# A graph attention layer on eight cores: layer-norm statistics moved one chunk closer to their use, activation passes moved behind the weights' exponential, adjacency loaded in half-size groups

## The chip, the cores and the metric

The kernel runs on the 8 cores of one Trainium2 chip. Each core computes 1,024 of the 8,192 output rows and talks to no other core. The metric is the device time in microseconds of the slowest core. Engines are named as the profile names them: PE (matrix engine; PEld its weight loads), DVE (vector), ACT (scalar), POOL (GpSimd, which also issues the adjacency loads), SP (which issues the loads of x).

## What is computed

The reference, cut to what matters (x is 8192 x 256, adj is 8192 x 8192 of 0 and 1 as int32):

```python
h = relu(layernorm(x))
# hyperbolic layer on h, curvature 1: per node only norms, the time component and
# two fixed matrices enter, so each node gets a scale r and a logit t = r * (h . v)
e = (h' @ a1) + (h' @ a2).T
att = softmax(where(adj > 0, e, -9e15), axis=1)     # row term cancels in the softmax
h_prime = att @ h'
out = x + expmap0(sigmoid(logmap0(proj(elu(h_prime)))))
```

Because the row term cancels, the weight of node j is exp(t_j) wherever adj is 1. The kernel forms, for its 1,024 columns, sum over j of (weight_j * scaled h_j) with a 0/1 mask, and a pair of 16-bit parts (high and low) of the scaled h keeps the precision.

## The kernel before

**Tiles and chunks.** The 8,192 nodes are 64 tiles of 128; eight tiles are a chunk (`CHUNKS`, c = 0 to 7). For every tile the matrix engine multiplies two parts (high, low) of the scaled h by a mask of 128 x 1024 and accumulates over all 64 tiles in PSUM (`tile_a`, lines 764 to 778): twelve matmuls a tile. Behind the last tile comes a tail (evictions, a 256-wide product, elu, sigmoid, norms, stores) that the change does not touch.

**Loads.** SP loads x chunk by chunk (`load_x`, line 346) into a ring of 48 tiles; from chunk 3 on it first waits until a certain adjacency group has landed (`X_AFTER`, line 46, waited for in line 353). POOL loads the adjacency of the core, int32 cast to bf16 on the way, in 16 groups of 4 tiles (`load_a`, line 396) into a ring of 40 tiles; the last group of the first 40 tiles must wait until the weights that sit in its slots are used (`joined`), and later groups wait until PE has used the old tiles (`used_a`).

**Work for a tile and who does it.**
- DVE `bn` (line 882): mean and variance of x, one instruction a tile; `mean_sums` (line 887): one small instruction a chunk that gives the biases of the relus.
- ACT `relu` (line 475): relu of the centred x with its row sum; `square` (line 481): row sum of squares.
- DVE `product` (line 909): h . v, one a tile, needs the tile's relu.
- ACT `high` (line 486): scaled h in fp16; DVE `low` (line 1069): the remainder, needs `high`.
- DVE `mask` (line 918): adjacency > 0 times a power of two.

**Work for a chunk.** DVE `chain(c)` (line 939) computes the scale and the weight of the chunk's 128 x 8 nodes in some fifteen small steps, each dependent on the one before. It waits for ACT's roots of the chunk (`roots_ready`, first step is the reciprocal in line 946), hands over to ACT for a square root (lines 505, 508), for a logarithm (line 513) and, once `tv` is ready (line 975), for the weights' exponential (`weigh`, line 518), and ends with `w_ready` (line 997), for which ACT's `high` of the chunk waits, and `inverse_ready` (line 999), for which POOL's `mean_parts` waits; PE waits for those (`parts_ready`). Between the steps `chain` calls a generator of fillers (`fillers(c)`, line 1072): first the 8 masks and 8 lows of chunk c-1, then for c from 2 on the 8 products of chunk c+1, then the 8 statistics of chunk c+2 and their `mean_sums`. `FIRST_OTHERS` (line 936) says how many fillers go ahead of the wait for the roots.

**Order on ACT** (line 541 on), iteration c: relus of chunk c+1 with the root, the logarithm of chunk c between them; `weigh(c)`; 6 squares of chunk c+1; the 8 `high` of chunk c with the other 2 squares between them; then `root_logs(c+1)` and `roots(c+1)` (lines 495, 500), which need all squares of chunk c+1.

**Order on POOL** (line 440 on), iteration c: `mean_parts(c)`, `variance(c+2)`, `sum_rest(c+1)`, then two adjacency groups where their turn has come (c = 2, 3, 4).

A slow path for very wide weights stands behind a flag on each engine; it does not run on these inputs. A power iteration for a bound (`BOUND_AT`, lines 748 and 1033) is threaded between the fillers.

Of the kernel before, what the change touches and what calls it, by code (L numbers as in the profile page):

```python
# [31 lines left out]
P = 128  # L32
DH = D // P
ROWS = N // CORES
TILES = N // P
# [5 lines left out]
HALF = 4  # L41
XRING = 48
RING = 40
GROUP = 4
GROUPS = TILES // GROUP
X_AFTER = {3: 1, 4: 3, 5: 5, 6: 7, 7: 9}
WEIGHT_TILES = 4
MEANS = 3
WA = ROWS + 4
# [49 lines left out]
def gnn_kernel(nc, x_nodes, x_rows, adj_a, w_gcn, weights, out):  # L99
    with ExitStack() as ctx:  # L100
# [193 lines left out]
            return x_nodes[a * P * D:b * P * D].rearrange("(p f) -> p f", p=P)  # L294

        def adj_group(q):
            size = GROUP * P * ROWS
            return adj_a[q * size:(q + 1) * size].rearrange("(p t i) -> p t i", p=P, t=GROUP)

        xrow_v = x_rows.rearrange("(k p) d -> p k d", p=P)  # L300
        out_v = out.rearrange("(k p) d -> p k d", p=P)
# [87 lines left out]
        @block.gpsimd  # L389
        def _(pool):  # L390
            pool.memset(ident[:, :], 0.0).then_inc(ident_cleared, 1)
            pool.wait_ge(ident_cleared, 1)
            pool.affine_select(out=ident[:, :], in_=ident[:, :], compare_op=ALU.not_equal, fill=1.0, base=0,
                               pattern=[[-1, P]], channel_multiplier=1).then_inc(ident_set, 1)

            def load_a(q):
                b = (q + 1) * GROUP
                after(pool, used_a, b - RING)
                if b == RING:
                    pool.wait_ge(joined, 2)  # L400
                slots = slice((b - GROUP) % RING, (b - 1) % RING + 1)
                pool.dma_start(ring[:, slots, 0:ROWS], adj_group(q)).then_inc(adj_loaded[q], 16)  # L402

            parting = Chain(pool, part_step)

            def variance(c):

                cs = slice(*CHUNKS[c])
                pool.wait_ge(v_stats, CHUNKS[c][1])
                pool.tensor_tensor(var[:, cs], st[:, cs, 1], st[:, cs, 4], ALU.subtract).then_inc(part_step, 1)  # L410
                parting.n += 1
                parting(pool.tensor_tensor(gr[:, cs], st[:, cs, 2], st[:, cs, 5], ALU.add))
                parting(pool.tensor_tensor(var[:, cs], var[:, cs], var[:, cs], ALU.mult))
                parting(pool.tensor_scalar(gr[:, cs], gr[:, cs], 4.0 / D, 4.0 * LN_EPS, ALU.mult, ALU.add))
                pool.tensor_tensor(var[:, cs], gr[:, cs], var[:, cs], ALU.add).then_inc(var_ready, 1)

            def sum_rest(c):

                cs = slice(*CHUNKS[c])
                pool.wait_ge(h_squared, CHUNKS[c][1])  # L420
                pool.tensor_tensor(hs[:, cs], hs[:, cs], h_chunk(c)[:, :, 0], ALU.subtract).then_inc(time_ready, 1)

            def mean_parts(c):

                cs = slice(*CHUNKS[c])
                a, b = CHUNKS[c]
                slots = slice(a % RING, (b - 1) % RING + 1)
                part = [ring[:, slots, ROWS + i] for i in range(MEANS)]
                pool.wait_ge(inverse_ready, c + 1)
                after(pool, used_a, b - RING)  # L430
                parting(pool.tensor_copy(part[0], inv[:, cs]))  # L431
                parting(pool.tensor_tensor(inv[:, cs], inv[:, cs], part[0], ALU.subtract))
                parting(pool.tensor_copy(part[1], inv[:, cs]))
                pool.tensor_tensor(part[2], inv[:, cs], part[1], ALU.subtract).then_inc(parts_ready, 1)

            pool.wait_ge(x_loaded[0], 16)
            for q in range(0, RING // GROUP - 1):
                load_a(q)
            sum_rest(0)
            for c in range(len(CHUNKS)):  # L440
                mean_parts(c)
                if c + 2 < len(CHUNKS):
                    variance(c + 2)
                if c + 1 < len(CHUNKS):
                    sum_rest(c + 1)
                if c == 0:
                    load_a(RING // GROUP - 1)
                for q in range(RING // GROUP, GROUPS):
                    if c > 1 and CHUNKS[c - 2][0] < (q + 1) * GROUP - RING <= CHUNKS[c - 1][0]:
                        load_a(q)  # L450
            pool.wait_ge(low_ready, 6 * RT)
            pool.memset(spare_flat, 0.0).then_inc(spare_cleared, 1)

            pool.wait_ge(flag_ready, 1)
            is_wide = pool.value_load(wide_flag[0:1, 0:1])
            with pool.If(is_wide != 0):
                pool.wait_ge(fast_done, 1)
                for j in range(RT // BRT):
                    after(pool, block_free, j)
                    for q in range(GROUPS):  # L460
                        first = (j + 1) * ROWS_B % ROWS
                        src = adj_group(q)[:, :, first:first + ROWS_B]
                        pool.dma_start(adjw[:, q * GROUP:(q + 1) * GROUP, :], src).then_inc(block_loaded, 16)

        @block.scalar
        def _(act):
# [74 lines left out]
            for c, (a, b) in enumerate(CHUNKS):  # L541

                ahead = list(range(*CHUNKS[c + 1])) if c + 1 < len(CHUNKS) else []
                for t in ahead[0:3]:
                    relu(t)
                root = q_sqrt(c)
                next(root)
                for t in ahead[3:4]:
                    relu(t)
                next(root, None)  # L550
                for t in ahead[4:6]:
                    relu(t)
                acosh(c)
                if c == 0:
                    gram_copy()
                for t in ahead[6:]:
                    relu(t)
                weigh(c)
                if c == 0:
                    joined_copy()  # L560
                sooner = 2 if c == 0 else 6
                for t in ahead[0:sooner]:
                    square(t)
                for i, t in enumerate(range(a, b)):
# [302 lines left out]
        def _(dve):  # L867
# [44 lines left out]

            def mask(t):

                if t % GROUP == 0:
                    dve.wait_ge(adj_loaded[t // GROUP], 16)
                edges = mask_tile(t)[:, 0:ROWS]
                dve.tensor_scalar(edges, edges, 0.0, beta[:, t:t + 1], ALU.is_gt, ALU.mult).then_inc(mask_ready, 1)  # L918

# [13 lines left out]
                dve.scalar_tensor_tensor(out=var[:, cs], in0=gr[:, cs], scalar=4.0 / D, in1=var[:, cs],  # L933
                                         op0=ALU.mult, op1=ALU.add).then_inc(var_ready, 1)

            FIRST_OTHERS = 3
            FIRST_MORE = {0: 0, 1: 14}

            def chain(c, others):

                cs = slice(*CHUNKS[c])
                a, b = CHUNKS[c]
                for _ in range(FIRST_MORE.get(c, FIRST_OTHERS)):
                    next(others, None)
                dve.wait_ge(roots_ready, c + 1)
                step.go(dve.reciprocal(tmp[:, cs], sd[:, cs]))
# [124 lines left out]

            def fillers(c):

                if c:
                    for t in range(*CHUNKS[c - 1]):
                        mask(t)
                        yield
                        low(t)
# [1 line left out]
                else:  # L1080
# [3 lines left out]
                    for t in range(*CHUNKS[0]):  # L1084
                        product(t)
                        next(var_1, None)
                        yield
                if 0 < c < len(CHUNKS) - 1:
                    for t in range(*CHUNKS[c if c == 1 else c + 1]):
                        product(t)  # L1090
                        yield
                if c + 2 < len(CHUNKS):
                    for t in range(*CHUNKS[c + 2]):
                        bn(t)
                        yield
                    mean_sums(c + 2)
                if c == 1:
                    for t in range(*CHUNKS[2]):
                        product(t)
                        yield  # L1100

# [308 lines left out]
```

## Time and profile before

| what | us |
|---|---|
| median of 3 runs | 188.23 (187.82 to 189.74) |
| the profiled execution | 188.74 |
| its span on the slowest core (core 1) | 187.2 |
| spans of all cores | 183.4 to 187.2 |
| busy on that core: PE, DVE, ACT, POOL | 137.8, 137.2, 115.2, 33.4 |

All rows are of core 1, the slowest, unless said. Starts are counted from the span's first instruction. A row of the timeline gives start, length, engine, line, operation and in brackets how long the engine stood idle before it and for whom. Instructions of one engine overlap a little, so the pitch (start to start) is shorter than the length. The profiled execution stands 0.51 us above the median; a change worked out in its rows is applied to the median.

### The profile page before, as it was taken

The numbers are of one execution on the slowest core, as the hardware profiler recorded it, in microseconds if no ns is written. First come the engines' busy times: TensorE is split into PE (matmuls) and PEld (weight loads), VectorE is DVE, ScalarE is ACT, GpSimd is POOL, SyncE is SP. The second block draws the span as 40 slices with busy tenths as digits, with TensorE's granted clock in tenths as the row PEclk, the third lists the DMA queues.
The fourth block names the chain that finished last, engine by engine and source line by source line (L and its number), as shares of the span: only waits on it lengthen the run. The fifth ranks groups of instructions, "written<-read, shape, count | busy, mean of one in ns | idle before, by whom it ended". The sixth has DMA issues, their size and how long they took to land.

```text
span 187.2 us, 4139 instructions; the slowest of 8 cores (183.4 to 187.2 us)
## 1 busy us (share of the span) xinstructions
PE 137.8 (74%) x883; PEld 93.1 (50%) x883; DVE 137.2 (73%) x606; ACT 115.2 (62%) x430; POOL 33.4 (18%) x93
## 2 busy tenths in 40 slices
PE   0039209994999999999899879999999989930000
PEld 0028105662566666766566446666666648820000
DVE  0487999969999996997998599698860134674680
ACT  3099689859889788489579569915100023778710
POOL 1391035005002501601331030203100000000000
PEclk9999956999699999999999979999999999995555
DMA  4999999999999999999999999999560000000033
GB/s 113 364 295 183 175 159 174 260 179 170 218 225 168 156 234 184 170 228 219 176 177 264 180 162 166 147 162 168 88 224 4 0 2 2 4 4 0 0 132 99
DMA packets 12205, 28.23 MB, mean 151 GB/s; under 512 B 528, under 2 KB 2576, under 8 KB 11280
## 3 DMA queue, kind: packets, MB, share of 16 engines
q0 software_dynamic: 8448, 16.78, 58.8%
q1 hardware_dynamic: 3584, 11.01, 18.0%
q8 instruction: 9, 0.15, 0.3%
q14 instruction: 20, 0.16, 0.3%
q10 hardware_dynamic: 144, 0.13, 0.2%
HBM read 43.65 MB, written 1.05 MB: 239 GB/s over the span
## 4 chain that ended last, share of the span: by engine, by line
DMA 36%; PE 29%; another core or an unknown queue 17%; DVE 6%; issue 4%; ACT 2%; POOL 2%; DVEq 1%; SPq 0%; ACTq 0%; POOLq 0%
DMA ring<-adj_a 27%; PE psum L775 12%; DMA xs<-x_nodes 9%; PE psum L777 6%; PE psum L776 6%; PE psum L807 3%; POOL ring L402 2%; PE psum L812 2%; DVE st L882 1%; DVE xs L1247 1%; ACT xs L615 1%; PE psum L792 1%; ACT xs L620 1%; DVE xs L1220 0%
## 5 line engine op out<-in xcount | busy, mean ns | idle before, releaser
L775 PE MATMUL psum<-ring,g 128*128 128x512 bf16 x256 | 99.6, 389 | 14.4 <-DVE g L1069 14.4
L777 PE MATMUL psum<-ring,g 128*128 128x259 bf16 x256 | 71.6, 280 | 0.0
L776 PE MATMUL psum<-ring,g 128*128 128x256 bf16 x256 | 71.2, 278 | 0.0
L777 PEld LDWEIGHTS psum<-ring,g 128*128 128x128 f16 x256 | 25.4, 99 | 32.1 <-issue 3.0
L475 ACT ACTIVATE xs<-xs,s 128x256 f32<-128x256 f32 x64 | 31.7, 497 | 12.5 <-DVE s L887 6.3
L775 PEld LDWEIGHTS psum<-ring,g 128*128 128x128 f16 x256 | 25.6, 100 | 18.9 <-issue 15.5
L918 DVE TENSOR_SCALAR ring<-ring,s 128x1024 bf16<-128x1024 bf16 x64 | 31.6, 494 | 1.2 <-DMA ring<-adj_a 1.2
L882 DVE BATCH_NORM_STATS2 st<-xs 128x6 f32<-128x256 f32 x64 | 22.8, 412 | 13.0 <-DMA xs<-x_nodes 12.8
L486 ACT ACTIVATE g<-xs,s 128x256 f16<-128x256 f32 x64 | 28.3, 498 | 4.8 <-DVE s L997 4.8
L1069 DVE SCALAR_TENSOR_TENSOR g<-xs,s,g 128x256 f16<-128x256 f32 x64 | 30.2, 472 | 0.4 <-issue 0.3
L776 PEld LDWEIGHTS psum<-ring,g 128*128 128x128 f16 x256 | 25.4, 99 | 3.8
L481 ACT ACTIVATE junk_a<-xs 128x255 bf16<-128x255 f32 x64 | 25.8, 403 | 0.0
L909 DVE SCALAR_TENSOR_TENSOR junk_v<-xs,v 128x255 bf16<-128x255 f32 x64 | 24.5, 418 | 0.3 <-issue 0.2
L581 ACT ACTIVATE xs<-psum,sc 128x512 f32<-128x512 f32 (+1 forms) x4 | 2.0, 584 | 21.3 <-PE psum L777 21.3
L402 POOL DMA_DIRECT2D ring<-adj_a x16 | 12.4, 776 | 6.1 <-DMA xs<-x_nodes 5.9
L431 POOL CAST ring<-s 128x8 bf16<-128x8 f32 x8 | 2.0, 255 | 63.4 <-DVE s L999 63.4
L481 ACT ACTIVATION_READ_ACCUMULATOR junk_a<-xs 128x1 f32 x64 | 12.1, 189 | 0.0
L475 ACT ACTIVATION_READ_ACCUMULATOR xs<-xs,s 128x1 f32 x64 | 12.0, 188 | 0.0
L733 PE MATMUL psum<-ring 128*128 128x256 f32 x4 | 2.0, 666 | 12.6 <-DVE ring L1017 12.6
L807 PE MATMUL psum<-wj,xs 128*128 128x257 f32 x32 | 8.3, 382 | 0.2 <-issue 0.2
L505 ACT ACTIVATE s<-s 128x8 f32<-128x8 f32 x8 | 1.7, 211 | 10.0 <-DVE s L958 10.0
L733 PEld LDWEIGHTS psum<-ring 128*128 128x128 f32 x4 | 1.2, 323 | 12.7 <-issue 12.6
(146 smaller groups left out, 145.9 us busy)
## 6 DMA issues: line engine op xcount, KB each, us to landing
ring<-adj_a POOLq DMA_DIRECT2D x16, 1024.0 KB, 41.9
xs<-x_nodes SPq DMA_DIRECT2D x7, 1024.0 KB, 10.5
xs<-x_nodes SPq DMA_DIRECT2D x2, 512.0 KB, 6.4
xs<-x_rows SPq DMA_DIRECT2D x1, 1024.0 KB, 5.5
out_rows<-xs SPq DMA_DIRECT2D x3, 256.0 KB, 2.6
ring<-weights SPq DMA_DIRECT2D x1, 384.0 KB, 7.3
ring<-weights SPq DMA_DIRECT2D x1, 256.0 KB, 7.5
out_rows<-xs SPq DMA_DIRECT2D x1, 128.0 KB, 2.3
```

The source lines that it names most:

```text
L402: pool.dma_start(ring[:, slots, 0:ROWS], adj_group(q)).then_inc(adj_loaded[q], 16)
L475: act.activation(h_tile(t), h_tile(t), ACT.Relu, bias=nsum[:, t:t + 1], scale=2.0, accum_out=hs[:, t:t + 1]).then_inc(h_ready, 1)
L481: act.activation(junk_a[:, t % 2, 1:D], h_tile(t)[:, 1:D], ACT.Square, accum_out=ny2[:, t:t + 1]).then_inc(h_squared, 1)
L486: act.activation(g[:, t, 0, :], h_tile(t), ACT.Copy, scale=gr[:, t:t + 1]).then_inc(high_ready, 1)
L775: pe.matmul(acc_a[h][0], lhs, mask[:, ROWS_B:ROWS_B + BANK], **flags)
L776: pe.matmul(acc_b[h], lhs, mask[:, 0:ROWS_B], **flags)
L777: i = pe.matmul(acc_a[h][1], lhs, mask[:, ROWS_B + BANK:ROWS + MEANS], **flags)
L807: pe.matmul(zp[k % ZBUFS], agg[:, h, rows], wj[:, h, :], start=(h == 0), stop=False)
L882: stats.go(dve.bn_stats(st[:, t, :], h_tile(t)))
L909: dve.scalar_tensor_tensor(out=junk_v[:, t % 2, 1:D], in0=h_tile(t)[:, 1:D], scalar=1.0, in1=v[:, 1:D], op0=ALU.mult, op1=ALU.mult, accum_ ...
L918: dve.tensor_scalar(edges, edges, 0.0, beta[:, t:t + 1], ALU.is_gt, ALU.mult).then_inc(mask_ready, 1)
L1069: dve.scalar_tensor_tensor(out=g[:, t, 1, :], in0=h_tile(t), scalar=gr[:, t:t + 1], in1=g[:, t, 0, :], op0=ALU.mult, op1=ALU.subtract).the ...
```

## The change

It changes nothing of what is computed. The adjacency goes in 32 groups of 2 tiles. Statistics of chunk c+1 (not c+2) now stand in chain c, a few behind each mask and low (`STATS_BEHIND`), and the products of chunk c+1 stand at the end of the fillers. Thirteen fillers go ahead of the wait for the roots, not three. Chain 1 has no statistics any more, and all products of chunks 1 and 2. On ACT, from c = 2 on, the relus of chunk c+1 stand behind `weigh(c)`; and 4, not 6, squares go ahead of the `high` passes. On POOL `sum_rest` stands ahead of `variance`, 8 groups are issued ahead of `sum_rest(0)` and 10 behind. The waits of SP for adjacency are set anew, each two tiles earlier (before after 8, 16, 24, 32, 40 tiles; now after 6, 14, 22, 30, 38).

```diff
-GROUP = 4
-GROUPS = TILES // GROUP
-X_AFTER = {3: 1, 4: 3, 5: 5, 6: 7, 7: 9}
+ADJ = tuple((t, t + 2) for t in range(0, TILES, 2))
+GROUPS = len(ADJ)
+X_AFTER = {3: 2, 4: 6, 5: 10, 6: 14, 7: 18}
...
             pool.wait_ge(x_loaded[0], 16)
-            for q in range(0, RING // GROUP - 1):
+            FIRST_LOADS = 8
+            FILLS = next(q for q in range(GROUPS) if ADJ[q][1] > RING - WEIGHT_TILES)
+            ROUND = next(q for q in range(GROUPS) if ADJ[q][1] > RING)
+            for q in range(FIRST_LOADS):
                 load_a(q)
             sum_rest(0)
+            for q in range(FIRST_LOADS, FILLS):
+                load_a(q)
             for c in range(len(CHUNKS)):
                 mean_parts(c)
+                if c + 1 < len(CHUNKS):
+                    sum_rest(c + 1)
                 if c + 2 < len(CHUNKS):
                     variance(c + 2)
-                if c + 1 < len(CHUNKS):
-                    sum_rest(c + 1)
                 if c == 0:
-                    load_a(RING // GROUP - 1)
-                for q in range(RING // GROUP, GROUPS):
-                    if c > 1 and CHUNKS[c - 2][0] < (q + 1) * GROUP - RING <= CHUNKS[c - 1][0]:
+                    for q in range(FILLS, ROUND):
+                        load_a(q)
+                for q in range(ROUND, GROUPS):
+                    if c > 1 and CHUNKS[c - 2][0] < ADJ[q][1] - RING <= CHUNKS[c - 1][0]:
                         load_a(q)
...
                 ahead = list(range(*CHUNKS[c + 1])) if c + 1 < len(CHUNKS) else []
-                for t in ahead[0:3]:
+                soon = ahead if c < 2 else []
+                for t in soon[0:3]:
                     relu(t)
...
-                for t in ahead[6:]:
+                for t in soon[6:]:
                     relu(t)
                 weigh(c)
+                if not soon:
+                    for t in ahead:
+                        relu(t)
                 if c == 0:
                     joined_copy()
-                sooner = 2 if c == 0 else 6
+                sooner = 2 if c == 0 else 4
...
-            FIRST_OTHERS = 3
-            FIRST_MORE = {0: 0, 1: 14}
+            FIRST_OTHERS = 13
+            STATS_BEHIND = (0, 0, 1, 1, 2, 2, 1, 1)
...
-                for _ in range(FIRST_MORE.get(c, FIRST_OTHERS)):
+                for _ in range((0, FIRST_OTHERS + 1)[c] if c < 2 else FIRST_OTHERS):
                     next(others, None)
...
             def fillers(c):
-                if c:
-                    for t in range(*CHUNKS[c - 1]):
+                if c > 1:
+                    left = list(range(*CHUNKS[c + 1])) if c + 1 < len(CHUNKS) else []
+                    for i, t in enumerate(range(*CHUNKS[c - 1])):
+                        mask(t)
+                        yield
+                        low(t)
+                        yield
+                        for _ in range(STATS_BEHIND[i] if left else 0):
+                            bn(left.pop(0))
+                            yield
+                    if c + 1 < len(CHUNKS):
+                        mean_sums(c + 1)
+                        for t in range(*CHUNKS[c + 1]):
+                            product(t)
+                            yield
+                elif c:
+                    for t in range(*CHUNKS[0]):
                         mask(t)
                         yield
                         low(t)
...
-                if 0 < c < len(CHUNKS) - 1:
-                    for t in range(*CHUNKS[c if c == 1 else c + 1]):
-                        product(t)
-                        yield
-                if c + 2 < len(CHUNKS):
-                    for t in range(*CHUNKS[c + 2]):
+                if c == 0:
+                    for t in range(*CHUNKS[2]):
                         bn(t)
                         yield
-                    mean_sums(c + 2)
+                    mean_sums(2)
                 if c == 1:
-                    for t in range(*CHUNKS[2]):
+                    for t in range(CHUNKS[1][0], CHUNKS[2][1]):
                         product(t)
                         yield
```

## Rows read from the trace of the kernel before

**Rows 1.** Who waited for whom: engine, line, releaser: us in total, times, longest

```profile
PE psum L775 <- DVE g L1069: 14.4, 4, 8.6
DVE st L882 <- DMA xs<-x_nodes: 12.8, 6, 5.5
```

**Rows 2.** Timeline of PE: matmuls two at a pitch, and two behind an idle stretch

```profile
31.91 0.38 PE L775 MATMUL psum<-ring,g 128*128 128x512 bf16 x1
...
34.53 0.38 PE L775 MATMUL psum<-ring,g 128*128 128x512 bf16 x1
...
92.59 0.38 PE L775 MATMUL psum<-ring,g 128*128 128x512 bf16 x1 [0.66 <-DVE g L1069]
...
108.85 0.38 PE L775 MATMUL psum<-ring,g 128*128 128x512 bf16 x1 [2.15 <-DVE g L1069]
```

**Rows 3.** Stretches: busy us (instructions) of each engine, granted clock, DMA share, GB/s

```profile
93.00:104.00 11.00, 11.00 (x78) 7.39 (x77) 9.31 (x44) 9.07 (x39) 3.00 (x8) 1.00 1.06 215
...
109.00:113.40 4.40, 4.40 (x20) 2.43 (x19) 4.37 (x19) 3.14 (x15) 0.72 (x3) 0.61 1.07 166
```

**Rows 4.** Chain that ended last, in order of time: start us, us, what

```profile
94.06 10.75 DMA xs<-x_nodes
...
152.94 0.13 PE psum L777
```

**Rows 5.** Timeline of DVE, chains 1, 2 and 3

```profile
39.70 0.75 DVE L882 BATCH_NORM_STATS2 st<-xs 128x6 f32<-128x256 f32 x2 [1.59 <-DMA xs<-x_nodes]
...
45.93 0.48 DVE L918 TENSOR_SCALAR ring<-ring,s 128x1024 bf16<-128x1024 bf16 x1
...
60.19 0.49 DVE L918 TENSOR_SCALAR ring<-ring,s 128x1024 bf16<-128x1024 bf16 x1
60.59 0.48 DVE L1069 SCALAR_TENSOR_TENSOR g<-xs,s,g 128x256 f16<-128x256 f32 x1
...
73.00 2.71 DVE L882 BATCH_NORM_STATS2 st<-xs 128x6 f32<-128x256 f32 x8 [1.72 <-DMA xs<-x_nodes]
```

**Rows 6.** Timeline of DVE, chains 6 and 7 and the last masks

```profile
108.23 0.48 DVE L1069 SCALAR_TENSOR_TENSOR g<-xs,s,g 128x256 f16<-128x256 f32 x1
...
121.45 0.20 DVE L946 RECIPROCAL s<-s 128x8 f32<-128x8 f32 x1 [1.75 <-ACT s L500]
...
126.09 0.16 DVE L975 TENSOR_TENSOR s<-s 128x8 f32<-128x8 f32 x1
...
126.28 0.43 DVE L1069 SCALAR_TENSOR_TENSOR g<-xs,s,g 128x256 f16<-128x256 f32 x1
...
135.30 0.49 DVE L918 TENSOR_SCALAR ring<-ring,s 128x1024 bf16<-128x1024 bf16 x1 [0.79 <-DMA ring<-adj_a]
```

**Rows 7.** Timeline of ACT, iteration 1's end and the relus of iteration 4

```profile
42.22 0.51 ACT L486 ACTIVATE g<-xs,s 128x256 f16<-128x256 f32 x1 [1.58 <-DVE s L997]
...
43.84 2.50 ACT L486 ACTIVATE g<-xs,s 128x256 f16<-128x256 f32 x6
...
46.63 0.22 ACT L500 ACTIVATE s<-s 128x16 f32<-128x16 f32 x1
...
76.08 0.51 ACT L475 ACTIVATE xs<-xs,s 128x256 f32<-128x256 f32 x1 [2.02 <-DVE s L887]
...
77.09 0.49 ACT L475 ACTIVATE xs<-xs,s 128x256 f32<-128x256 f32 x1
```

**Rows 8.** The reciprocal that begins each chain, core 1, ns min/median/max, first and last start

```profile
L946 DVE RECIPROCAL s<-s x8: 187/196/203, 17.0 to 121.5; 128x8 f32<-128x8 f32 x8
```

**Rows 9.** The same line on core 3

```profile
L946 DVE RECIPROCAL s<-s x8: 185/196/202, 18.3 to 121.7; 128x8 f32<-128x8 f32 x8
```

**Rows 10.** The adjacency's loads: ns of one issue on POOL, and us to landing

```profile
L402 POOL DMA_DIRECT2D ring<-adj_a x16: 740/742/961, 7.7 to 94.5; - x16
...
DMA to landing us min/median/max: 15.2/41.9/72.5
```

**Rows 11.** Timeline of POOL, the first parts of the means

```profile
26.15 0.46 POOL L431 CAST ring<-s 128x8 bf16<-128x8 f32 x1 [9.62 <-DVE s L999]
```

More of the change, by code:

```diff
@@ L296, in adj_group @@
         def adj_group(q):
-            size = GROUP * P * ROWS
-            return adj_a[q * size:(q + 1) * size].rearrange("(p t i) -> p t i", p=P, t=GROUP)
+            a, b = ADJ[q]
+            return adj_a[a * P * ROWS:b * P * ROWS].rearrange("(p t i) -> p t i", p=P, t=b - a)
         xrow_v = x_rows.rearrange("(k p) d -> p k d", p=P)
@@ L396, in load_a @@
             def load_a(q):
-                b = (q + 1) * GROUP
+                a, b = ADJ[q]
                 after(pool, used_a, b - RING)
-                if b == RING:
+                if RING - WEIGHT_TILES < b <= RING:
                     pool.wait_ge(joined, 2)
-                slots = slice((b - GROUP) % RING, (b - 1) % RING + 1)
+                slots = slice(a % RING, (b - 1) % RING + 1)
                 pool.dma_start(ring[:, slots, 0:ROWS], adj_group(q)).then_inc(adj_loaded[q], 16)
@@ L462, in _ @@
                         src = adj_group(q)[:, :, first:first + ROWS_B]
-                        pool.dma_start(adjw[:, q * GROUP:(q + 1) * GROUP, :], src).then_inc(block_loaded, 16)
+                        pool.dma_start(adjw[:, slice(*ADJ[q]), :], src).then_inc(block_loaded, 16)
         @block.scalar
@@ L547, in _ @@
                 next(root)
-                for t in ahead[3:4]:
+                for t in soon[3:4]:
                     relu(t)
                 next(root, None)
-                for t in ahead[4:6]:
+                for t in soon[4:6]:
                     relu(t)
@@ L913, in mask @@
             def mask(t):
-                if t % GROUP == 0:
-                    dve.wait_ge(adj_loaded[t // GROUP], 16)
+                for q, (a, _) in enumerate(ADJ):
+                    if t == a:
+                        dve.wait_ge(adj_loaded[q], 16)
                 edges = mask_tile(t)[:, 0:ROWS]
@@ L1405 @@
             "x_rows": np.ascontiguousarray(x[rows]),
-            "adj_a": loads(columns, [(t, t + GROUP) for t in range(0, TILES, GROUP)]),
+            "adj_a": loads(columns, ADJ),
         })
```

## The prediction, before the changed kernel had run

> **What bounds the kernel now.** I read the waits first, then PE's timeline with its clock, then DVE and ACT against each other over one chunk.
>
> The waits [rows 1]: PE waits 14.4 us for `low`, of which 8.6 is the start of the kernel; so only 5.8 us of idle lies inside the 64 tiles. DVE waits 12.8 us for x, 5.5 of it at the start, 7.3 inside: the late x chunks.
>
> PE's timeline [rows 2]: six tile quarters go by in 34.53 - 31.91 = 2.62 us, 0.437 each, 1.75 us a tile, 14.0 a chunk. Its last idle stretch ends at 108.85, when chunk 5 begins; from there it runs without a pause to 153.07 [rows 4]. That is 44.2 us for 24 tiles, where 24 x 1.747 = 41.9; the rest is one clock fall (4.4 us granted 0.61 between its two levels, 2.4 and 1.2 GHz, so 1.7 us lost, [rows 3]) and 0.6 of small matmuls. The clock fell behind an idle stretch of 2.15 us; behind one of 0.66 it stayed at 1.00 [rows 2, 3]. So the end is set by when PE gets its last late `low`, plus what is left to multiply.
>
> DVE's chains begin at 17.0 and, seven later, at 121.5 [rows 8]: 14.9 us a chunk. Before chains 2 and 4 the statistics wait for x, 1.59 and 1.72 us [rows 5]. PE is thus starved a little by DVE, and DVE by x.
>
> **What the change does, part by part.**
>
> *The x waits go.* Chunk 7 of x was issued at 94.06 and landed 10.75 later [rows 4]. Its issue now comes two tiles earlier: 24 tiles took 135.30 - 94.06 = 41.2 us with one x chunk among them [rows 4, 6], so up to 1.7 each, 3.4 us, and it lands near 101. Its first statistic now stands among the thirteen fillers of chain 6, some 3 us ahead of that chain's reciprocal, at about 110 by the sum below. So 7.3 us of DVE waiting disappear; were x 9 us later, they would return.
>
> *What is late next: ACT's relus.* Before, the sums of chunk c+1 existed a chunk ahead, and its 8 relus filled ACT's time while DVE walked through the chain. Now the sums exist only near the end of the masks, and the relus stand behind `weigh`. ACT has nothing to do between the roots of chunk c and the sums of c+1, and all its work of the chunk comes after. As the roots of c+1 stand at the end of that work, and DVE's next chain waits for them, this is a closed loop. I count one turn from the reciprocal of a chain (time 0).
>
> - Reciprocal to `tv`: 126.09 - 121.45 = 4.64 in chain 7 with ten masks and lows between [rows 6]; they have a pitch of 0.40 [rows 5], so the small steps take 0.64. Now there stand six of them and four statistics; eight statistics take 2.71, the first two 0.75 [rows 5], a pitch of 0.33, length 0.42. 0.64 + 6 x 0.40 + 4 x 0.33 = 4.36.
> - `tv` to the last statistic: 126.28 - 126.09 = 0.19 [rows 6], and 0.42 long. From its end to the first relu: 76.08 - 75.71 = 0.37 [rows 5, 7]. First relu at 5.34.
> - 8 relus at 0.505 (77.09 - 76.08 = 1.01 for two, [rows 7]): 4.04, to 9.38.
> - 4 squares. Two pairs of `high` and square take 43.84 - 42.22 = 1.62; six highs take 2.50, pitch 0.40 [rows 7]. So a square is 0.41: 1.6, to 10.98.
> - 4 pairs, 3.24, to 14.22; 4 highs and the two roots: from 43.84 to the exponential's end at 46.85 are 3.01 with six highs, less two highs 2.21; then 0.10 to hand over to DVE, an estimate from 0.14 between the end of a `low` (108.23 + 0.48) and PE's start at 108.85 [rows 2, 6].
>
> Sum: 16.53 us a turn. `w_ready` does not hold it: it stands behind the fifth product, near 8.6, before the highs at 10.98. DVE's own way round is nearly as long. Its products now wait for relus (the added wait); queued behind them are the steps to `w_ready`, the parts for POOL, and the next masks. The last ends near 9.9; the first `low` waits for the first `high`, 10.98 + 0.51, and starts at 11.56; the thirteen fillers are through at 16.1. So ACT's way decides, by 0.4. Bounds: if ACT's waits cost nothing, 16.1 (DVE's way); if the 0.2 to 0.3 of extra waits seen beside other steps come in, 16.8.
>
> *Chains 0 and 1.* Chain 0 is as before. Chain 1 loses 8 statistics and the x wait: masks of chunk 1 start at 45.93 - 1.59 - 8 x 0.33 - 0.2 = 41.5, and 13 fillers (10 x 0.40 + 3 x 0.33, and 0.1) end near 46.5. ACT's highs may start at 42.22 - 1.59 = 40.63, and its roots end 3.24 + 2.21 + 0.10 later, 46.2. The reciprocal of chain 2 is at 46.5.
>
> *Sum on core 1.* Reciprocal of chain 6: 46.5 + 4 x 16.53 + 0.3 (steps of the bound that fall into turns) = 112.9. First `low` of chunk 6 starts 11.56 later; PE starts 0.62 behind a start of `low` (108.85 - 108.23, [rows 2, 6]): 125.1. Sixteen tiles are 27.95, small matmuls 0.6: 153.6, against 153.07. PE's idle stretches would be near 0.4 (chunk 2), 2.5, 0.9, 2.6 and 0.7 (chunk 6): falls of the clock behind the second and fourth, hidden in the next, shorter stretch. The last chunk's masks come by 137 and its adjacency by 135; PE wants them at 139. So the end moves by +0.5: chunks 1 and 2 come earlier, chunks 4 and 6 later.
>
> *The slowest core.* Before, late x made core 1 last. The loop takes x out of it, and leaves the start: core 3's first reciprocal is at 18.3, core 1's at 17.0 [rows 8, 9], and nothing later makes up for it. Bounds 0 and 1.3; I take 1.2. Sum +1.7 on 188.23: **189.9 us**.
>
> *Adjacency in 32 issues.* An issue takes POOL 0.74 (0.96 at most, [rows 10]); a half-size one is not in the trace: 0.37 if it goes by bytes, 0.96 at most; I take 0.74. Eight ahead of the first sum take 5.9, less than nine did; ten more take 7.4, under the 9.62 that POOL idled before the first parts [rows 11]. At 0.96 that cover is just gone and PE starts late by the excess. Later four issues (3.0) stand between `variance(c+2)`, released near 5, and `mean_parts`, wanted by PE at 12.2: done near 11.5, nothing to pay. The loads themselves are issued some 7 us later than before, behind the variance; with 15 us to landing at least and 41.9 in the median [rows 10] there is work queued, so nothing. Masks can start after two tiles instead of four, worth at most the 0.79 seen at 135.30, and PE does not wait there: nothing.
>
> *A rule against it.* Before, 24 tiles are six groups in 41.2 us with an x chunk, at most 6.9 us a group, while one takes 41.9 to land [rows 4, 6, 10]: about six are under way at once, so what is fixed in a transfer overlaps with others. The Trainium skill, "DMA: Bandwidth & Descriptors", section "Anatomy of one DMA", puts a fixed 2.0 us on each transfer, and "Bandwidth" asks for a MiB or more each. By that, 16 more would cost 32 us if they came one after another. The trace speaks against one after another.
>
> **The rivals.**
>
> *Faster: the loop does not close.* If ACT's late start were absorbed, DVE would need what its work takes, about 14 us, and PE would not pause again after its start. Gone would be 5.8 us of idle [rows 1] and the clock falls behind its two longer stretches, 1.7 each by the one in [rows 3]: 9.2, 179.0. It decides below 16.1 a turn; each 0.25 us of a turn is 1 us at the end. For it: the x waits are real. Against it: roots, sums and relus wait for each other in program order. Chance 0.17, partial gains included.
>
> *Slower: the clock falls once more.* PE's idle before chunk 6 is 0.7 in the sum. If it is above what the clock bears (between 0.66, borne, and 2.15, not borne), 1.7 is lost with nothing behind to hide it: 191.6. It decides with the first idle stretch that is enough. The Trainium skill, "TensorE: Matmul & The Clock Gate", Part 1, says the clock goes to its lower level by recent idleness; the trace agrees with 0.61 behind 2.15. Chance 0.18.
>
> *Slower: adjacency falls behind.* PE wants the last two tiles at about 149.5; they landed by 135.3. Sixteen added groups must each cost over 0.85 us to show. At two issue times each (1.5) the last lands 24 later, 10 past need: 200. Chance 0.04.
>
> **How the numbers follow.** The forecast's case has 0.58: its own range is 187.5 to 191.9 (0.25 a turn, four turns, and 0 to 1.3 for the start). Unexplained remains 0.03. A difference under about 1% (below 186.3, above 190.1) this measurement cannot tell from none. Of the forecast's 0.58, 0.42 lies within and 0.16 above. Faster: 0.14 of the first rival and 0.02; within: 0.42 and 0.03 of the first rival; slower: 0.16 + 0.18 + 0.04 and 0.01. That is 0.16, 0.45, 0.39. The range, 185.0 to 193.0, leaves out most of the first rival and the third.
>
> **What would show it.** Right: DVE's wait for x only at the start; a new wait of `product` (line 909) for relus and of `low` for `high` in each chain, some 1 to 1.5 us each; ACT idle some 4 us a chunk between the roots and its relus; reciprocals 16.5 apart from chain 2 on; PE idle before chunks 3 and 5; all cores alike but for their starts. Wrong: reciprocals 14 to 15.5 apart (first rival); granted clock under 0.7 behind the start of chunk 6 (second); masks waiting for adjacency (third); the first matmul later than 29 (POOL's issues).

## The result and the profile after

The changed kernel takes 192.22 us (median of 4 runs, 191.78 to 192.43). The kernel before took 188.02 beside it (4 runs, 187.36 to 189.74). The ratio is 1.021, with an interval from 1.014 to 1.028: slower by 2.1%. The forecast was 189.9, 0.9% above the 188.23 of before; 192.22 lies inside its range (185.0 to 193.0), but above what the forecast's own case allowed (187.5 to 191.9) and closest to its second rival (191.6). The profiled run took 192.06, its slowest core, core 6, spans 190.5.

The waits of the changed kernel, core 6 (engine, line, releaser: us in total, times, longest):

```profile
PE psum L785 <- DVE g L1080: 17.3, 6, 8.7
ACT s L511 <- DVE s L969: 15.0, 8, 3.0
DVE st L892 <- DMA xs<-x_nodes: 6.6, 2, 6.2
...
DVE g L1080 <- ACT g L492: 5.1, 5, 1.1
DVE junk_v L919 <- ACT xs L481: 4.4, 5, 0.9
```

Against [rows 1]: DVE's wait for x is down to the start of the kernel (6.2 of 6.6). Two new waits stand in its place, five times each: the products wait 0.9 for relus, the first `low` 1.1 for the first `high`. PE now waits 8.6 us inside its 64 tiles, where it waited 5.8.

Timeline of DVE in the changed kernel, core 6, one turn of the chain, from reciprocal to reciprocal:

```profile
98.09 0.20 DVE L957 RECIPROCAL s<-s 128x8 f32<-128x8 f32 x1 [0.23 <-ACT s L506]
...
102.45 0.16 DVE L986 TENSOR_TENSOR s<-s 128x8 f32<-128x8 f32 x1
...
103.13 0.17 DVE L897 SCALAR_TENSOR_TENSOR s<-st 128x8 f32<-128x8 f32 x1
...
104.17 0.42 DVE L919 SCALAR_TENSOR_TENSOR junk_v<-xs,v 128x255 bf16<-128x255 f32 x1 [0.87 <-ACT xs L481]
...
109.54 0.48 DVE L1080 SCALAR_TENSOR_TENSOR g<-xs,s,g 128x256 f16<-128x256 f32 x1 [1.10 <-ACT g L492]
...
113.77 0.42 DVE L892 BATCH_NORM_STATS2 st<-xs 128x6 f32<-128x256 f32 x1
...
114.42 0.20 DVE L957 RECIPROCAL s<-s 128x8 f32<-128x8 f32 x1 [0.23 <-ACT s L506]
```

ACT in the same turn:

```profile
99.84 0.21 ACT L511 ACTIVATE s<-s 128x8 f32<-128x8 f32 x1 [1.84 <-DVE s L969]
...
103.40 0.51 ACT L481 ACTIVATE xs<-xs,s 128x256 f32<-128x256 f32 x1 [0.48 <-DVE s L897]
...
107.35 0.40 ACT L487 ACTIVATE junk_a<-xs 128x255 bf16<-128x255 f32 x1
...
108.94 0.49 ACT L492 ACTIVATE g<-xs,s 128x256 f16<-128x256 f32 x1
...
112.12 1.69 ACT L492 ACTIVATE g<-xs,s 128x256 f16<-128x256 f32 x4
...
114.10 0.21 ACT L506 ACTIVATE s<-s 128x16 f32<-128x16 f32 x1
```

This is the closed loop of the prediction: statistics, sums, relus, squares, `high`, roots, reciprocal. It turns in 114.42 - 98.09 = 16.33 us; the chains before were 14.9 apart [rows 8].

Ahead of these turns, DVE on core 6: the first mask of chunk 1, a step of the bound, and the reciprocal of chain 2.

```profile
42.52 0.48 DVE L929 TENSOR_SCALAR ring<-ring,s 128x1024 bf16<-128x1024 bf16 x1
...
48.17 0.16 DVE L1053 TENSOR_SCALAR sc<-psum 128x2 f32<-128x2 f32 x1 [0.47 <-PE psum L766]
48.28 0.20 DVE L957 RECIPROCAL s<-s 128x8 f32<-128x8 f32 x1
```

What the loop does to PE, core 6 (its timeline, the first matmul of chunks 2 to 6, and the last of all tiles):

```profile
60.69 0.38 PE L785 MATMUL psum<-ring,g 128*128 128x512 bf16 x1 [0.29 <-DVE g L1080]
...
77.15 0.38 PE L785 MATMUL psum<-ring,g 128*128 128x512 bf16 x1 [1.45 <-DVE g L1080]
...
93.85 0.38 PE L785 MATMUL psum<-ring,g 128*128 128x512 bf16 x1 [2.46 <-DVE g L1080]
...
110.18 0.38 PE L785 MATMUL psum<-ring,g 128*128 128x512 bf16 x1 [2.22 <-DVE g L1080]
...
126.50 0.38 PE L785 MATMUL psum<-ring,g 128*128 128x512 bf16 x1 [2.22 <-DVE g L1080]
...
156.48 0.27 PE L787 MATMUL psum<-ring,g 128*128 128x259 bf16 x1
```

And three stretches, first of core 6, then of core 1, whose span is 188.5 (busy us and instructions of PE, PEld, DVE, ACT, POOL; then the granted clock, the DMA share and GB/s):

```profile
93.00:109.00 16.00, 14.00 (x94) 9.26 (x96) 13.69 (x58) 11.34 (x47) 5.16 (x13) 1.00 1.06 200
109.00:125.00 16.00, 14.00 (x94) 9.26 (x96) 13.88 (x58) 11.72 (x48) 2.58 (x11) 1.00 1.08 160
125.00:131.00 6.00, 4.50 (x19) 2.50 (x20) 5.10 (x15) 5.55 (x20) 0.51 (x1) 0.72 1.04 158
...
93.00:109.00 16.00, 15.74 (x96) 9.89 (x96) 13.36 (x59) 11.34 (x45) 5.39 (x14) 0.89 1.06 203
109.00:125.00 16.00, 14.15 (x97) 9.26 (x96) 13.84 (x58) 11.73 (x48) 2.35 (x10) 1.00 1.07 158
125.00:131.00 6.00, 5.09 (x35) 3.42 (x36) 5.69 (x18) 4.97 (x18) 0.51 (x1) 1.00 1.07 165
```

Both cores lose the same time to one clock fall: 0.28 x 6.00 = 1.7 us on core 6, 0.11 x 16.00 = 1.8 on core 1. On core 1 it falls in chunk 4, PE is that much longer at work there, and its wait before chunk 5 shrinks to 0.55: the fall is hidden in a wait. Core 1's first matmul of chunk 5, and the last of all its tiles:

```profile
109.59 0.38 PE L785 MATMUL psum<-ring,g 128*128 128x512 bf16 x1 [0.55 <-DVE g L1080]
...
154.22 0.27 PE L787 MATMUL psum<-ring,g 128*128 128x259 bf16 x1
```

On core 6 it falls in chunk 6, behind which no wait is left. Its last tile ends at 156.48 + 0.27 = 156.75; core 1's ends at 154.49. Cores 0 and 4 show the same fall in chunk 6 as core 6, the other four the same as core 1. The three with the fall in chunk 6 span 189.6 to 190.5, the five others 186.9 to 188.7. The kernel before ended near 153.07 [rows 4].

### The profile page after: what moved, and what is told of

The parts are those of the page before. It is cut to its first block, busy times and chain, and to the rows that moved or that the text cites. A ratio compares the mean times of both kernels' runs of the same rounds, so it can differ in the third digit from the quotient of the medians.

```text
span 190.5 us, 4162 instructions; the slowest of 8 cores (186.9 to 190.5 us)
## 1 busy us (share of the span) xinstructions
PE 136.9 (72%) x867; PEld 92.9 (49%) x883; DVE 139.9 (73%) x606; ACT 115.0 (60%) x430; POOL 43.8 (23%) x109
## 4 chain that ended last, share of the span: by engine, by line
PE 31%; ACT 23%; issue 19%; DVE 18%; DMA 3%; DVEq 1%; ACTq 1%
PE psum L785 12%; ACT xs L481 9%; PE psum L786 7%; ACT junk_a L487 7%; PE psum L787 6%; DVE st L892 4%; ACT g L492 4%; DMA xs<-x_nodes 3%; PE psum L817 3%; DVE g L1080 2%; PE psum L822 2%; DVE xs L1269 1%; DVE ring L929 1%; ACT xs L625 1%; DVE s L957 1%
## 5 line engine op out<-in xcount | busy, mean ns | idle before, releaser
L785 PE MATMUL psum<-ring,g 128*128 128x512 bf16 x240 | 93.5, 390 | 17.3 <-DVE g L1080 17.3
L492 ACT ACTIVATE g<-xs,s 128x256 f16<-128x256 f32 x64 | 29.1, 493 | 3.0 <-DVE s L1008 3.0
L919 DVE SCALAR_TENSOR_TENSOR junk_v<-xs,v 128x255 bf16<-128x255 f32 x64 | 25.9, 420 | 5.3 <-ACT xs L481 4.4
L892 DVE BATCH_NORM_STATS2 st<-xs 128x6 f32<-128x256 f32 x64 | 24.7, 412 | 6.6 <-DMA xs<-x_nodes 6.6
L402 POOL DMA_DIRECT2D ring<-adj_a x32 | 23.3, 730 | 7.5 <-DMA xs<-x_nodes 6.5
L410 POOL TENSOR_TENSOR s<-st 128x8 f32<-128x8 f32 x6 | 1.3, 214 | 35.3 <-DVE st L892 35.3
L421 POOL TENSOR_TENSOR s<-s,xs 128x8 f32<-128x8 f32 x8 | 3.6, 449 | 25.0 <-ACT junk_a L487 25.0
## 6 DMA issues: line engine op xcount, KB each, us to landing
ring<-adj_a POOLq DMA_DIRECT2D x32, 512.0 KB, 32.4
```

Source lines behind the costliest of these rows:

```text
L492: act.activation(g[:, t, 0, :], h_tile(t), ACT.Copy, scale=gr[:, t:t + 1]).then_inc(high_ready, 1)
L785: pe.matmul(acc_a[h][0], lhs, mask[:, ROWS_B:ROWS_B + BANK], **flags)
L892: stats.go(dve.bn_stats(st[:, t, :], h_tile(t)))
L919: dve.scalar_tensor_tensor(out=junk_v[:, t % 2, 1:D], in0=h_tile(t)[:, 1:D], scalar=1.0, in1=v[:, 1:D], op0=ALU.mult, op1=ALU.mult, accum_ ...
```

## The experiments

The theory: the loop sets the pace, the loads of the change cost nothing, and the exposed clock fall (one with no later wait to hide it) adds 1.7 us on some core of every run. Its rivals: the loads or the POOL order cost the time; the falls cost everywhere; the loop is not what holds DVE. They ran in three sets, each on one chip: first the loads alone, the order alone, all stretches filled and the open loop; then the change once more, the half squares, the groups alone and x earlier still; then the other four. Ratios go to the kernel before on the same chip, which took 190.1, 190.1 and 187.9 us. Rows are of each run's slowest core unless another is named.

**The loads alone, and the order alone.** The first kernel is the one before with 32 groups, the POOL order they bring and the new pace of x. The second is the changed one with 16 groups and the old pace:

```
-GROUP = 4
-X_AFTER = {3: 1, 4: 3, 5: 5, 6: 7, 7: 9}
+ADJ = tuple((t, t + 2) for t in range(0, TILES, 2))
+X_AFTER = {3: 2, 4: 6, 5: 10, 6: 14, 7: 18}
```

> The kernel before with the loads of the change alone: 32 groups of 2 tiles, x two tiles earlier, POOL's new order of issues; statistics, relus and products stay where they were. If the closed loop of relus behind the weights' exponential is what holds the changed kernel, this one has no such loop: the waits of the statistics for x shrink from 7.3 us to 1 to 4, chains are 14.2 to 15.5 apart, and the time is 183 to 187. If instead the 32 issues or the half-size groups cost, it is 189 or more, with masks or PE's parts waiting for POOL.

> The changed kernel with the loads of before: 16 groups of 4 tiles, x after 8, 16, 24, 32, 40 tiles, nine groups issued before the first sum. If the loop sets the pace, chains stay 16.3 to 16.5 apart and the time stays within 1 us of the changed kernel's 192.2. If the half-size groups cost something in the changed kernel, it falls by that, to 188 to 190.

Loads alone: 186.52 us, ratio 0.983 (0.974 to 0.991), as expected, though the waits for x inside the tiles fell to 4.8 us and not to 1 to 4. Order alone: 192.41, ratio 1.011 (1.007 to 1.014). So the change holds a gain and a loss, and the loss is all in the order. Reciprocals with the order alone (ns min/median/max, first and last start), on its slowest core:

```profile
L957 DVE RECIPROCAL s<-s x8: 178/203/204, 18.0 to 130.5; 128x8 f32<-128x8 f32 x8
```

They end 112.5 us behind the first, in the whole change 113.1 (17.6 to 130.7). The loop hides the loads, their gain too.

**Group size or pace?** The kernel with the loads alone, but x behind the same tiles as in the kernel before (first line added), or still earlier (second):

```
-X_AFTER = {3: 2, 4: 6, 5: 10, 6: 14, 7: 18}
+X_AFTER = {3: 3, 4: 7, 5: 11, 6: 15, 7: 19}
+X_AFTER = {3: 2, 4: 6, 5: 9, 6: 12, 7: 16}
```

> The kernel before with 32 groups of two tiles and the POOL order that they bring, but x paced behind the same tiles as before (each x chunk 2 tiles later than in the run that took groups and pace together, 186.5). If the gain of that run is the pace (x asked for earlier), this one is within 1% of the kernel before (187 to 190). If it is the smaller groups (each lands sooner, so x is released sooner and the masks start sooner), it is 185.5 to 187.5.

> The kernel before with the loads of the change and x for chunks 5, 6 and 7 asked for one, two and two groups earlier still, since there chunk 6's statistics waited 2.25 us for x and TensorE's 2.70 us idle at 91.88 followed from it. If x holds there, that stall goes to about 0.5 and the time to 184 to 185.5. If the transfers share one rate and adjacency only moves back by as much, the masks wait instead (VectorE behind the ring over 6 us where it was 4.3) and the time is 186 to 188.

Groups alone: 190.71, ratio 1.003 (1.000 to 1.007): 16 more transfers neither cost nor bring anything that can be told. Earlier still: 188.59, ratio 0.995 (0.992 to 0.998), most of the gain gone. DVE's waits for x and for adjacency with the pace of the change, with groups alone, and with x earlier still:

```profile
DVE st L888 <- DMA xs<-x_nodes: 10.1, 5, 5.3
DVE ring L925 <- DMA ring<-adj_a: 4.3, 5, 1.2
```

```profile
DVE st L888 <- DMA xs<-x_nodes: 15.6, 6, 6.3
...
DVE ring L925 <- DMA ring<-adj_a: 2.0, 3, 1.0
```

```profile
DVE ring L925 <- DMA ring<-adj_a: 10.2, 10, 2.0
...
DVE st L888 <- DMA xs<-x_nodes: 7.2, 2, 6.4
```

Without the start x waits are 4.8, 9.3 and 0.8 us, adjacency waits 4.3, 2.0 and 10.2. What x gains, adjacency pays; of the three the pace of the change has the least sum (9.1, against 11.3 and 11.0).

**The clock.** The changed kernel with matmuls into an unused bank, so that PE is not idle before chunks 3 to 6 (6, 9, 9 and 9 of them), and later before chunk 6 alone:

```
                 tile_a(t)
+                for _ in range({23: 6, 31: 9, 39: 9, 47: 9}.get(t, 0)):   # second kernel: {47: 9}
+                    pe.matmul(psum[:, 6, 0:DH * D], g[:, 0, 0, 0:P],
+                              g[:, 0, :, :].rearrange("p s d -> p (s d)"), start=True, stop=True)
```

> The changed kernel with matmuls on spare PSUM behind tiles 23, 31, 39 and 47 (6, 9, 9, 9 of 512 columns, 1.3 and 1.9 us), in the stretches in which PE stands idle; their results are not used. If the slowest core is the one whose clock falls behind its last idle stretch (1.7 us with nothing behind it to hide it), no core shows a granted clock under 1.00 behind the start of chunk 6 and the time falls by 1.5 to 2, to 190.5. If that clock is not what makes the slowest core, or idle time is not what makes it fall, it stays at 192 or rises by what the added matmuls delay.

> The changed kernel with nine matmuls into an unused bank behind tile 47 alone, ahead of chunk 6. If only the fall at chunk 6 costs time (falls in chunks 4 and 5 are hidden by the next wait), it is as fast as with all four stretches filled, 190.8, though a granted clock of about 0.9 shows in 93 to 109 or 109 to 125 on most cores. If each fall costs, it stays at 191.8 to 192.6. If the fall moves to chunk 7 or the end, 192 with the low clock behind 133 us.

All four: 190.82, ratio 1.004 (1.000 to 1.007), 1.6 less than the order alone on the same chip; no core's granted clock leaves 1.00 after 60 us. Before chunk 6 alone: 190.35, ratio 1.014 (1.012 to 1.016) on a chip where before took 187.91. The stretches of its core 2:

```profile
93.00:109.00 16.00, 15.78 (x96) 9.90 (x96) 13.36 (x58) 11.34 (x47) 5.40 (x14) 0.89 1.06 203
109.00:125.00 16.00, 15.64 (x104) 10.14 (x105) 13.62 (x58) 11.73 (x48) 2.37 (x10) 1.00 1.07 157
125.00:131.00 6.00, 5.73 (x39) 3.63 (x38) 5.92 (x18) 4.74 (x17) 0.51 (x1) 1.00 1.07 172
```

Six cores show such a fall in chunk 4 and span 186.5 to 188.2, two show none and span 188.9 and 189.1; none shows one in chunk 6. The time is that of the kernel without any fall, so only the exposed one costs. There was no run of the unaltered change on that chip; this rests on its time being alike elsewhere, which the next run bears out.

**The change once more**, beside others:

> The changed kernel, nothing altered, so that it stands beside the others of this set on one chip. The clock theory (an idle stretch of about 2.2 us before a chunk sometimes takes TensorE's clock down; the slowest core is one on which that falls before chunk 6, where nothing behind it hides the loss) expects 191.5 to 192.8, and some cores at a granted clock below 0.8 around 125 to 133 us while others stay at 1.00 there and show their fall around 93 to 109. If the time of the changed kernel depends on the chip as that of the kernel before does (x and adjacency landing later), it lies over 193.5.

192.59, ratio 1.016 (1.012 to 1.021). It took 192.22 in the first measurement, and the order alone took 192.41 on another chip; the kernel before moves from 187.9 to 190.1. Cores 0, 2 and 6 show 0.79 in 125 to 133, cores 1, 4, 5 and 7 show 0.89 or 0.90 in 93 to 109, core 3 neither. Core 2 is the slowest (190.8), but core 3, whose first reciprocal is the latest of all (18.59), spans 190.3 without a fall: in this run the exposed fall sets the time by only 0.5 over a late start.

**Which way round the loop decides?** Squares over half the columns from chunk 3 on (norms are then left wrong):

```
+                last = D if t < CHUNKS[2][1] else D // 2
-                act.activation(junk_a[:, t % 2, 1:D], h_tile(t)[:, 1:D], ACT.Square,
+                act.activation(junk_a[:, t % 2, 1:last], h_tile(t)[:, 1:last], ACT.Square,
```

> The changed kernel with the eight squares of each of chunks 3 to 7 taken over columns 1 to 127 only, so that the norms are left wrong. By the row of 8 columns (208 ns) and that of 255 (400 ns) a square of 127 columns takes some 0.30, and ScalarE's way round one turn of the loop is 0.8 us shorter. The forecast's claim is that ScalarE's way decides by only 0.4 over VectorE's: then a turn goes from 16.4 to about 16.0, five turns bring 2.0, and the time is about 190.2. Rival: ScalarE's way alone sets the turn and VectorE has room: turns of 15.6, 4 us less, about 188. Second rival: VectorE sets the turn already: turns stay at 16.4 and the time at 192.

188.74, ratio 0.994 (0.992 to 0.998), 3.9 less than the change on the same chip. A square takes 0.29. The turn falls to 15.7 (on core 7 95.20 to 110.76 to 126.53), 0.7 less: more than the 0.4 that I gave ACT over DVE, less than ACT's own 0.8. DVE's way had come down too: its first `low` waits for a `high` behind four squares, and that wait fell from 1.1 to 0.7:

```profile
DVE g L1081 <- ACT g L493: 3.0, 5, 0.7
```

So 0.4 of ACT's saving is also in DVE's way of 16.1, which makes 15.7. The two ways are not separate. The turns are not all of the 3.9: the four from chain 2 to chain 6 take 63.6 (47.19 to 110.76) where the change took 66.1, which is 2.6. PE's idle stretch before chunk 6 is shorter too (1.4 on core 7), and no core's granted clock leaves 1.00 behind it, so the 1.7 of the exposed fall is gone as well.

**Opening the loop.** Statistics stay one chunk ahead but all stand behind the first four masks, the sums right behind them, the relus go back between ACT's steps, and six squares again stand ahead of `high`:

```
-                soon = ahead if c < 2 else []
+                soon = ahead
...
-                sooner = 2 if c == 0 else 4
+                sooner = 2 if c == 0 else 6
...
-            STATS_BEHIND = (0, 0, 1, 1, 2, 2, 1, 1)
+            STATS_BEHIND = (2, 2, 2, 2, 0, 0, 0, 0)
-            FIRST_OTHERS = 13
+            FIRST_OTHERS = 17
...
                             bn(left.pop(0))
+                            if not left:
+                                mean_sums(c + 1)
```

> The changed kernel with the loop opened: the 8 statistics of chunk c+1 stand behind the first four masks (two behind each), the sums right behind them, 17 fillers go ahead of the wait for the roots, and the relus of chunk c+1 stand between root, logarithm and exponential of chunk c again, as before the change; 6 squares ahead of the high passes. Statistics are still one chunk later than before the change. By the loop, ACT's way round falls from 16.4 to about 12.8 us and DVE's work (14.0 to 14.5) sets the pace: PE idles 0 to 3 us after its start and the time is 180 to 184. If the pace of the changed kernel came from the statistics amid the masks or from DVE's own work, chains stay over 16 apart and the time stays over 190.

186.90, ratio 0.983 (0.975 to 0.992). The loop is open, but the time is 3 to 7 us above what I expected. Which of the edits opened it, the place of the statistics or that of the relus, is not separated. On core 6:

```profile
L955 DVE RECIPROCAL s<-s x8: 189/196/203, 17.8 to 128.9; 128x8 f32<-128x8 f32 x8
```

```profile
PE psum L782 <- DVE g L1078: 8.4, 1, 8.4
...
PE psum L782 <- POOL ring L434: 5.8, 4, 1.8
DVE ring L926 <- DMA ring<-adj_a: 5.5, 6, 2.5
```

`low` holds PE at the start only. Now it is the means' parts, made by POOL at the end of each chain, and adjacency that hold: its chains are 15.9 us apart in the mean (14.5 from chain 2 to chain 3, 17.9 from chain 6 to chain 7), against 14.9 before [rows 8] and 16.2 in the change.

**Shortening the loop without leaving anything out.** `high` first, in turn with squares, and the last three highs behind the next chunk's roots; and the same with the chain begun two fillers sooner (the last two lines):

```
-                for i, t in enumerate(range(a, b)):
+                late = 3 if c > 1 and ahead else 0
+                for i, t in enumerate(range(a, b - late)):
                     high(t)
                     for t in ahead[sooner + i:sooner + i + 1]:    # sooner: 0 from chunk 2 on
                         square(t)
+                for t in ahead[sooner + b - late - a:]:
+                    square(t)
                 if ahead:
                     root_logs(c + 1)
                     roots(c + 1)
+                for t in range(b - late, b):
+                    high(t)
...
-            FIRST_OTHERS = 13
+            FIRST_OTHERS = 11
```

> The changed kernel, whole, with ScalarE's work put in another order from chunk 2 on: high and square alternate right behind the relus, and the last three highs stand behind the logarithm and root of the next chunk. ScalarE's way round the loop loses three highs (some 0.4 us each, 1.2), and VectorE's first low no longer waits 1.1 us behind four squares. If ScalarE's way decides until VectorE's does, turns go from 16.5 to 15.3 to 15.6 and five of them give about 5 us: 187 to 188.5. If VectorE's way is the 15.8 that the run with half squares showed and the wait for high does not belong to it, 188.7. If the late highs hold up the lows and so TensorE, or the loop is set elsewhere, 191 to 193.

> The same with each chain of chunks 2 to 7 begun two fillers sooner (11 instead of 13). If VectorE's place of the reciprocal holds the loop once ScalarE's way is shorter, the turn goes down by up to another 0.8 (mask and low or a statistic) and the time to 185 to 187; if the statistics, whose end stays where it is, hold it, this is the same as the run beside it. If adjacency and x hold by then, 186 to 187 in both.

Highs first: 185.84, ratio 0.991 (0.988 to 0.994), some 6.5 us less than the change takes on other chips. On core 5 the reciprocals stand at 64.11, 79.58, 95.11 and 110.53: 15.5 a turn, within the 15.3 to 15.6 expected. The next turn, to 127.06, is 16.5 and costs nothing: PE waits no more behind the start of chunk 6. No core's granted clock leaves 1.00 after 60 us, so the exposed fall is gone here too, and its 1.7 is part of the 6.5. Before chunks 3 to 5 PE now waits for POOL's parts of the means, 2.8 us in all. Sooner: 189.43, ratio 1.010 (1.007 to 1.012), a miss in the other direction: the turn is 16.5 again (64.19, 80.83, 97.35, 113.59 on core 1). The cause, in DVE's timeline there:

```profile
80.83 0.20 DVE L963 RECIPROCAL s<-s 128x8 f32<-128x8 f32 x1 [0.68 <-ACT s L506]
...
87.05 0.17 DVE L902 SCALAR_TENSOR_TENSOR s<-st 128x8 f32<-128x8 f32 x1
...
88.08 0.42 DVE L924 SCALAR_TENSOR_TENSOR junk_v<-xs,v 128x255 bf16<-128x255 f32 x1 [0.87 <-ACT xs L481]
```

The reciprocal now waits for ACT, and two more fillers lie between it and the sums: 6.2 us, in the run beside it 5.2 (core 5, from 79.58 to 84.81). In this loop, what was put behind the waiting step was paid in every turn. Whether still more fillers ahead of the reciprocal would gain was not tried; it waits for ACT only 0 to 0.5 us in the faster run, so little room is left there.

**A version that beats both.** The loads alone, with nine matmuls behind tile 31:

```
                 tile_a(t)
+                for _ in range({31: 9}.get(t, 0)):
+                    pe.matmul(psum[:, 6, 0:DH * D], g[:, 0, 0, 0:P],
+                              g[:, 0, :, :].rearrange("p s d -> p (s d)"), start=True, stop=True)
```

> The kernel before with the loads of the change (186.5 on this chip), and nine matmuls into an unused bank behind tile 31, where TensorE was idle 2.70 us and its clock fell. If that fall was exposed there, about 1 us less: 185.5. If later chunks fill it in anyway, the same 186.5; if the nine land on cores that had no idle time there, up to 2 us more, 188.

184.58, ratio 0.983 (0.980 to 0.985): the shortest time of all, and the same ratio as the loads alone on their chip (0.983). The 186.5 that was expected to stand against it was taken on that other chip. No core's clock falls after 60 us, yet what that is worth can't be told from the two ratios. The gain that is shown is the pace of x.

## Why the prediction came out as it did

- **The turn of the loop** held, nearly at each station. From the reciprocal: `tv` at 4.36 (forecast 4.36), first relu 5.31 (5.34), relus done 9.26 (9.38), first `high` 10.85 (10.98), reciprocal 16.33 (16.53); DVE's thirteen fillers done at 16.10 (16.1). ACT's margin over DVE was 0.23 (0.4). The new waits of DVE were 0.9 and 1.1 (1 to 1.5). That DVE's way stands on its own was wrong, as the half squares showed.
- **The x waits** went as forecast, and **32 issues** are free: 0.713 us each in the median against 0.74 taken, 32.4 us to landing. Groups alone cost 0.3%, with an interval that begins at none, so the overlap argument stands. The Trainium skill, "DMA: Bandwidth & Descriptors", section "Anatomy of one DMA", puts a fixed 2.0 us on each transfer; an estimate from that, for 16 more one after another, is 32 us, which groups alone do not show.
- **Chain 2** was too early in the sum. Core 6 began 0.6 late (17.63 against 17.0), so its reciprocal at 48.28 is 47.65 by core 1's clock, 1.15 behind the 46.5. Of that, 0.4 is the masks of chunk 1 (42.52 - 0.63 against 41.5), and 0.47 a wait that I had not seen: a step of the bound among the fillers, which waits for a small matmul on PE (line 766). The other 0.3 are longer fillers and that step itself. Only cores 0, 4 and 6 have this wait (0.44 to 0.49), the three whose clock later falls in chunk 6. They are also the three whose clock rose last: 0.50 to 0.52 was granted them from 31 to 34 us, 0.65 to 1.00 to the others.
- **The slowest core: the step that failed.** I took the core with the latest start (+1.2), and laid clock falls behind the second and fourth idle stretch, both hidden, with 0.7 idle before chunk 6. With chain 2 later, the idle stretches on core 6 came out as 0.29, 1.45, 2.46, 2.22 and 2.22 instead of 0.4, 2.5, 0.9, 2.6 and 0.7; there was one fall and not two, and it stood in chunk 6. That is the rival "the clock falls once more", with its price (1.7); the stretch in front of it is 2.22, where I had 0.7. So its condition came true in another way than it was put: it was not 0.7 that proved too much for the clock, the stretch was three times as long. That 192.22 still lies inside the range is owed to this rival. I gave it 0.18, and a slowing of over 1% less (0.39) than none that can be told (0.45). That all cores would be alike but for their starts was wrong for the same reason. The case's own range was also added up wrongly: 0.25 in each of four turns and 0 to 1.3 for the start give 187.7 to 191.0, not 187.5 to 191.9.
- **The sum again**, for the end of PE on core 6: forecast for core 1 +0.5; late start +0.6; chain 2 +1.15; four turns of 66.14 instead of 66.4, -0.3; clock fall +1.7. That is +3.65, and 156.75 - 153.07 = 3.68. Without the fall it would be +1.95, close to the forecast's +1.7, but by luck: chain 2 came 1.15 later than forecast, while start and turns took 0.6 and 0.3 less than in it. The profiled executions differ by 3.3 (188.74 and 192.06), as what follows PE's last tile took 0.4 less; the medians differ by 4.2, and the 0.9 between is within the spread of the kernel before (187.36 to 189.74).
- **The faster rival** was settled by the open loop: without it the kernel takes 186.9 (0.983 of the kernel before, so 185.1 by the 188.23 of the forecast), not 179, and the waits that then hold are adjacency's and those for POOL's parts.

## What to carry to other kernels

When work is moved behind a step that it will later feed, look for the closed loop: count one turn through all engines, in their order, and compare it with the pace of the engine that ends the kernel. Price a stall on TensorE twice, once as idle time and once as the clock that falls behind it, and ask of each fall whether a later wait hides it; the last chunk has none. Where a change bundles a gain with a loss, undo its parts one by one: here the new pace of x was worth 1.7% and was hidden by the order.

## What was unexpected on the hardware

- The same idle stretch takes the clock down on one core and not on another. On core 6 it stayed at 1.00 behind 2.46 and 2.22 us and fell behind the next 2.22; on core 1 it fell behind 2.46 and stayed at 1.00 behind 2.22 before chunk 6. Before the change it had fallen behind 2.15 [rows 2, 3], which the prediction took for more than the clock bears. The Trainium skill, "TensorE: Matmul & The Clock Gate", Part 1, ties the lower level to recent idleness. The runs agree: with PE's idle stretches filled there was no fall. Which of several like stretches brings it goes with when the clock first rose. In the three profiles with this order and unfilled stretches (the change twice, the order alone), 9 cores were granted 0.50 to 0.63 from 31 to 34 us: none of them falls in chunk 4, eight fall in chunk 6. Of the 15 others (0.64 to 1.00), 14 fall in chunk 4, one of these again in chunk 6. What links the two is not shown.
- An issue of two tiles (512 KB) takes POOL nearly as long as one of four (1024 KB): 0.713 us in the median, against 0.742 [rows 10].
- The kernel before, which waits for x, differs by 2 us between chips (187.9 and 190.1); the changed one, which does not, differs by 0.4 between its two measurements (192.22, 192.59). That the transfers make this difference is likely, but was not measured by itself.
